# Moving the projections of two batch groups forward, with dummy products ahead of one wait

## What was changed

Leads of the third and fourth group (numbers 2 and 3) are changed: the Q product starts three quarters earlier, the K product one, and the third group's V product two; the third group's normalisation starts one quarter earlier and its transposes two. The product of the value bias with the output weights, its operand and the addition of its result move forward by two, one and two quarters. Ahead of the wait for the first rows, TensorE executes 32 dummy products.

```diff
-    WARM_UP, WARM = 56, 8
+    WARM_UP, WARM, WARM_ROWS = 56, 8, 32
...
-    LEAD_NORM, LEAD_XT, LEAD_V = [0, -5, -4], [0, -5, -4], [0, 2]
-    LEAD_QK, LEAD_V_C = [[0, 0], [0, 1]], [-2, 2]
+    LEAD_NORM, LEAD_XT, LEAD_V = [0, -5, -3], [0, -5, -2], [0, 2, 2]
+    LEAD_QK, LEAD_V_C = [[0, 0, 3, 3], [0, 1, 1, 1]], [-2, 2, 2]
...
-                if u == T_WO + 4:
+                if u == T_WO + 2:
                     dve.wait_ge(bias_o_in, 16)
                     dve.wait_ge(bias_product, 1)
...
-                if u == T_WO:
+                if u == T_WO - 1:
                     dve.wait_ge(bias_v_in, 16 * C)
                     nc.vector.tensor_copy(bias_v_wide[:, :, :],
...
                     g, k = divmod(n, GB)
+                    if i == 0:
+                        warm(WARM_ROWS)
                     if q == 0:
                         pe.wait_ge(mrow_in, 16 * (n + 1))
...
-                if u == T_WO + 3:
+                if u == T_WO + 1:
                     pe.wait_ge(w_in["o"], 16)
                     pe.wait_ge(bias_wide_done, 1)
```

## What the kernel has to compute

```python
def attention(q, k, v):                       # q = layernorm(x), k = v = ctx
    Q, K, V = (split_heads(a @ w.T + b) for a, w, b in ...)
    scores = jnp.einsum('bhsd,bhtd->bhst', Q, K) / jnp.sqrt(jnp.float32(16))
    attn = jax.nn.softmax(scores, axis=-1)
    return merge_heads(jnp.einsum('bhst,bhtd->bhsd', attn, V)) @ w_o.T + b_o

def ffn(x):                                   # 256 -> 1024 -> 256
    h = jnp.square(jax.nn.relu(jnp.einsum('bsd,fd->bsf', x, W_fc)))
    y = jnp.einsum('bsf,df->bsd', h, W_proj)
    mem = 0                                   # five steps on the same y
    # reset = mem > 1; mem = 0.9 * mem + y - reset; count the steps with mem > 1
    return count / 5

x = x + attention(layernorm(x), ctx, ctx)
x = x + ffn(layernorm(x))
```

## Baseline

| what | before |
|---|---|
| time, median of 2 runs | 263.65 us (262.57 to 264.74) |
| the profiled execution's own time | 260.2 us |
| its span | 258.4 us |
| its mean granted clock of TensorE | 0.993 of full speed |
| TensorE busy with products | 235.6 us, 91% |
| VectorE busy | 190.4 us, 74% |
| ScalarE busy | 149.9 us, 58% |
| GpSimd busy | 134.6 us, 52% |
| chain of work that ended last | TensorE 69%, VectorE 18%, sync queue 3%, DMA 3% |

### One profiled run, no edit

The page is one execution under the profiler, slowest core; times in us unless marked ns, Lnnn a source line. Parts: engine busy times, 40 slices in busy tenths (PEclk is TensorE's granted clock), DMA queues, the critical chain, the costliest instruction groups (busy, mean ns, idle before and its releaser), DMA issues.

```text
span 258.4 us, 6284 instructions
## 1 busy us (share of the span) xinstructions
PE 235.6 (91%) x2388; PEld 219.2 (85%) x2388; DVE 190.4 (74%) x369; ACT 149.9 (58%) x294; POOL 134.6 (52%) x222
## 2 busy tenths in 40 slices
PE   6789999888788999999999999999799899999990
PEld 6689899888587899989998999899698799999980
DVE  5587879979967856589777978697869848653616
ACT  3664658538737675867676765566446465435430
POOL 6416598796793668168935593548345515030000
PEclk9999999999999999999999999999999999999997
DMA  5698328514404140324042403231100010010111
GB/s 197 199 329 227 99 83 222 145 34 120 134 16 122 43 125 4 103 63 126 0 146 62 123 4 102 67 97 30 45 0 4 2 43 0 7 37 0 44 41 41
DMA packets 22410, 21.24 MB, mean 82 GB/s; under 512 B 3046, under 2 KB 22118, under 8 KB 22374
## 3 DMA queue, kind: packets, MB, share of 16 engines
q1 hardware_dynamic: 22329, 20.82, 27.9%
q10 hardware_dynamic: 51, 0.01, 0.0%
HBM read 7.47 MB, written 2.10 MB: 37 GB/s over the span
## 4 chain that ended last, share of the span: by engine, by line
PE 69%; DVE 18%; issue 3%; SPq 3%; DMA 3%; ACT 2%; POOL 1%; POOLq 0%; DVEq 0%; ACTq 0%
PE p_y L941 19%; PE p_mm L830 5%; PE p_g L830 5%; PE p_g L831 5%; PE p_g L832 5%; PE p_mm L831 5%; PE p_mm L832 4%; PE p_s L873 4%; PE p_st L902 4%; DVE row_max L716 3%; DVE qk_rest L758 3%; PE p_t L839 2%; SPq L348 2%; PE p_o L1052 2%; DMA Q<-parts 2%
## 5 line engine op out<-in xcount | busy, mean ns | idle before, releaser
L941 PE MATMUL p_y<-w_proj_raw,h_act 128*128 128x256 f32 x240 | 58.8, 384 | 0.0
L423 POOL TENSOR_TENSOR prob<-prob 128x512 f16<-128x512 f32 x32 | 38.4, 1201 | 35.8 <-ACT prob L503 35.8
L716 DVE TENSOR_REDUCE row_max<-p_s 128x4 f32<-128x512 f32 x52 | 35.6, 684 | 28.7 <-PE p_s L873 26.6
L941 PEld LDWEIGHTS p_y<-w_proj_raw,h_act 128*128 128x128 f32 x240 | 43.2, 190 | 4.6
L503 ACT ACTIVATE prob<-p_st 128x512 f32<-128x512 f32 x64 | 38.1, 595 | 12.7 <-PE p_st L902 9.1
L830 PE MATMUL p_g<-x_hi,w_fc_hi 128*128 128x256 f32 x128 | 39.3, 307 | 0.0
L831 PE MATMUL p_g<-x_lo,w_fc_hi 128*128 128x256 f32 x128 | 36.1, 282 | 0.0
L832 PE MATMUL p_g<-x_hi,w_fc_lo 128*128 128x256 f32 x128 | 36.1, 282 | 0.0
L543 ACT ACTIVATE h_act<-p_g 128x512 f32<-128x512 f32 x32 | 19.1, 596 | 29.1 <-PE p_g L832 29.1
L787 DVE TENSOR_TENSOR prob<-prob 128x512 f16<-128x512 f32 x32 | 28.5, 890 | 0.0
L830 PEld LDWEIGHTS p_g<-x_hi,w_fc_hi 128*128 128x128 f32 x128 | 24.3, 190 | 0.3
(11 more groups left out here) (132 smaller groups left out, 620.5 us busy)
## 6 DMA issues: line engine op xcount, KB each, us to landing
K<-parts SPq DMA_DIRECT2D x42, 128.0 KB, 2.4
Q<-parts SPq DMA_DIRECT2D x42, 128.0 KB, 2.4
ctx_raw<-ctx_t SPq DMA_DIRECT2D x8, 256.0 KB, 2.6
out<-X SPq DMA_DIRECT2D x7, 256.0 KB, 2.1
X<-x SPq DMA_DIRECT2D x1, 1024.0 KB, 7.8
w_fc_raw<-wfc_t SPq DMA_DIRECT2D x1, 1024.0 KB, 10.4
w_proj_raw<-wproj_t SPq DMA_DIRECT2D x1, 1024.0 KB, 9.2
X<-x SPq DMA_DIRECT2D x2, 256.0 KB, 3.7
```

The lines of the kernel that those rows point to most:

```text
L423: nc.gpsimd.tensor_tensor(prob_lo[:, i % PB, :], prob[:, i % PB, :], prob_hi[:, i % PB, :], ALU.subtract).then_inc(plo_pool_done, 1)
L716: nc.vector.tensor_reduce(row_max[:, n % 3, HQ * q:HQ * (q + 1)], scores(i), AX.X, ALU.max).then_inc(max_done, 1)
L941: return nc.tensor.matmul(y_bank(g, k), h_act[:, buf, j, S * k:S * (k + 1)], W_raw["proj"][:, 2 * i + j, :], start=2 * i + j == 0 and (k = ...
```

## Timing with the edit

Run time went up by 1.9%.

| what | before | after |
|---|---|---|
| time, median | 263.11 us (262.39 to 264.93, 10 runs) | 269.12 us (266.97 to 271.26, 11 runs) |
| ratio of the comparable runs | | 1.0187, 95% interval 1.0152 to 1.0223 |
| the profiled execution, its span | 260.2, 258.4 us | 268.29, 266.5 us |
| mean granted clock of TensorE in it | 0.993 | 0.979 |
| TensorE, VectorE busy | 235.6, 190.4 us | 240.8, 193.8 us |

The kernel became slower by 1.87%, 4.9 us of 263.1. The medians stand 6.0 us apart, in part because two disturbed runs of after, left out of the ratio, are still in its median.

What follows compares the result with a forecast made beforehand. TensorE was taken to bound the kernel where the change acts, VectorE close behind. The start's 2.9 us lost minus 3.4 us of removed waits gave -0.5 us from 263.65, so 263.1 us, range 260.0 to 265.6.

Steps and rivals of the forecast that it cites:

- The loss at the start: Before the first scores: 1.8 us wait for normalised input plus 1.7 for dummies, minus 0.6 old wait, 2.9 us lost.
- only change places: At the start: the moved products and transposes swap order on TensorE and add no time to the sum.
- both should go: minus 3.4 us: TensorE's two waits for stacked rows, at the third and fourth group's first scores, vanish through earlier stacking, saving 3.4 us.
- I let these cancel: VectorE, busy 9.88 of 10 us from 40 to 50 us, eats freed wait; Q splits moving into gaps offset it.
- The strongest other side: Start loses its 2.9 us and full VectorE gives back only about one wait (1.5 us): about 265.1 us, slower.
- the opening sentence: Where the change acts, TensorE bounds the kernel, with VectorE close behind it.

## Looking back

### Why the prediction failed

The forecast was 263.1 us, a loss of 2.9 us at the start against a gain of 3.4 us from two waits for stacked rows. Measured were a ratio of 1.0187, +4.9 us. In what follows a kernel's lateness is read at its exps, the exponentials of the softmax, one for each quarter.

**The loss at the start was right in mechanism, and its sum too small.** A new wait of up to 1.8 us for the normalised input was forecast behind the transfer that ScalarE issues, and the trace shows 1.84; 1.7 us for 32 dummies, and it shows 1.7; the old wait of 0.59 us for the rows is gone. But the first transposed scores start at 32.79 instead of 28.93 us, 3.9 us late, and the exp of quarter 0 is 3.7 us late, where the sum said 2.9: the bias product and the transposes now come ahead of them, and the sum put these at nothing, as they "only change places". Without the 32 dummies the kernel took 266.2 us at a ratio of 1.0142, 1.2 us less, the intervals overlapping.

**The failed step is "both should go: minus 3.4 us", taken together with "the moved products and transposes only change places".** The waits did go; their 3.4 us did not come back. Between quarter 0 and quarter 20 the changed kernel did not gain 3.4 us on the kernel before but lost 4.4 more (from 3.7 to 8.1 us behind in the profiled executions). That is more than the timed runs say, as the profiled execution of before was a quick one: of their 4.9 us, 1.2 are left when the start's 3.7 are taken off, if these reach the end in full. Of the 5.4 us between the forecast and the measured time the start's sum then explains 0.8, and this step 4.6: 3.4 that did not come and 1.2 that were lost instead. So the main cause of the measured outcome is this missing gain, on top of the start:

- *Fourth group, timed both ways.* Its Q and K products alone, moved forward in the kernel before, made that slower by 0.70% (1.0019 to 1.0121), 1.8 us; put back in the changed kernel they took its ratio from 1.0187 to 1.0116. A product that moves forward lengthens the quarter that it enters: with this group alone forward, the lateness grew from 1.0 us at quarter 8 to 3.9 at quarter 10, by the 3 us of the two products. The quarters that it leaves stay about as long: quarters 10 to 13 take 8.04 us with both products in them, and 8.04 us without them at full clock, in the kernel with 24 more dummies there. TensorE waits there for the attention result on VectorE (0.71 us) and for the exp (1.25 us, which the dummies fill), and one product of VectorE takes 1.6 us instead of 0.75. About 3 us of work was moved from where it cost next to nothing to where it costs its full time, to save a wait of 1.9 us, of which 1.5 came back. The rest of this group's cost goes with the clock (below).
- *Third group, read from traces.* Its freed wait of 1.5 us was replaced by others. The twelve stacking transfers stand in one in-order queue with the transfer of the row maxima that the softmax of the next batch needs, and now all twelve stand ahead of it, where before the six of Q stood behind it: with the V product and the fourth group put back, ready rows were issued 2.5 us late and TensorE waited 2.1 us for them. In the changed kernel that wait is 0.9 us, plus 0.5 us for `ctx_lo`. Where only the fourth group was put back, GpSimd's queue, with the early V part in front, gave 1.0 us more. With the start eased and only the third group's Q and K and the bias product forward, the kernel still took 265.2 us, 1.0% over before; 1.6 us of lateness at the start are in that, so this group alone has no price of its own.
- *The clock.* In the changed kernel the granted clock is 0.50, which is the 1.2 GHz level, from 68 to 74 us, right behind TensorE's pauses of 0.71 and 1.25 us. The page "TensorE: Matmul & The Clock Gate" of the Trainium skill says in Part 1 that the chip passes all or half of the clock pulses by how busy TensorE has lately been; by that rule the fall stands behind the pauses, and the trace agrees; but in the kernel before a pause of 1.93 us was followed by no fall, so a pause alone did not settle it. With the fourth group alone forward it falls at the same quarter. With 24 dummies in that quarter it stays full in the profiled execution, whose exps are 1.8 us earlier at quarter 16 and 1.2 at quarter 19; yet over four timed runs nothing was gained. The mean granted clock is 0.982 in the changed kernel (ten timed executions), 0.981 with the fourth group alone forward (four), 0.989 with it put back (four) and 0.987 in the kernel before (eighteen). Over the 58 timed executions of these eight kernels the time rises, within each kernel, by about 2 us for 0.01 of mean clock less. So the clock is worth about 1.1 us of the 4.9 and about 1.2 of the 1.8 us that the fourth group alone costs; these are estimates from that slope. The prediction read the full clock of one quick execution and gave the clock no part in the sum.

**"I let these cancel"** (VectorE's fullness against better-placed splits) was the place where the failed step could have been seen. The quarters that the fourth group's products leave did not get shorter without 3 us of TensorE's work: VectorE and the softmax bound them just as tightly (VectorE was busy 5.57 of 6 us there, TensorE 4.59), and not TensorE alone, as the opening sentence had it.

**The strongest other side** named the right direction (one wait not given back, 265.1 us) and was too small, as it let the freed waits be worth about half at worst.

What stays open: how much of the start's 3.7 us reaches the end, as no kernel was timed with the costly start alone; how often the half clock comes in each kernel, and why; and what slowed three products of VectorE near quarter 20 of the changed kernel (1.0 us of its 8.1). The timed runs bear out the parts' sum (1.16% for start and third group, 0.70% for the fourth) and not each term.

### What to carry to other kernels

Before a product is moved out of a quarter, ask what bounds that quarter: if it is another engine, the product was free there, and its full time is paid where it goes, if TensorE bounds that place. A wait that a transfer ends is worth its removal only if what the earlier transfers push back in their in-order queues, the next small transfer that is on the path above all, costs less. Read the clock over several executions: the profiled one of before was quicker than all 18 that were timed beside the six trials, and its mean clock of 0.993 stood above their mean of 0.987.

### What the runs showed of the hardware

- Two pauses of TensorE one after the other, of 0.71 and 1.25 us, were followed by about 7 us at the 1.2 GHz level, in the middle of a kernel that keeps TensorE 90% busy. In the profiled kernel before, a pause of 1.93 us that ended at 72 us was followed by none; with the fourth group put back, a pause of 2.05 us at the same place of the program was followed by about 3 us. So the pause alone did not settle it.
- One stacking transfer of 128 KB occupies the sync queue for 0.6 us or more to issue: six took 3.8 us at least, and up to 7.2 us where they waited for their parts; a small transfer behind them waited for all of it.
- The same product on VectorE (128x512, f32 to f16) took 0.72 to 0.78 us at most places and 1.0 to 1.9 us at others. No run here shows why.
